# Attention over four batches: the row of maxima is copied after the eighth tile's exponentials, the next batch's first scores are issued after that tile's products

**Trace summary.** How to read it: one execution, slowest core, us unless ns; L and a number is a source line. 1 busy time by engine, 2 the same in 40 slices (tenths; PEclk the granted TensorE clock), 3 DMA queues, 4 the chain that set the end, 5 groups by cost and what they waited for, 6 DMA issues and landing times.

```text
span 331.7 us, 6100 instructions
## 1 busy us (share of the span) xinstructions
PE 281.0 (85%) x2509; PEld 133.8 (40%) x2509; DVE 177.7 (54%) x344; ACT 199.3 (60%) x231; POOL 138.1 (42%) x93
## 2 busy tenths in 40 slices
PE   1889969973489889798788699979999999999974
PEld 1653415241146556465557333233433243225333
DVE  3185265692557577567491854735782165172144
ACT  1133705583848877968739577677478737863720
POOL 1007054258147789776966420422062204230220
PEclk9999959996969999999977999999999999999998
DMA  7999950000000000000000000000100010001001
GB/s 171 278 347 332 202 82 0 1 2 0 0 2 2 0 3 2 2 2 3 0 2 5 0 2 0 0 2 0 32 2 1 2 32 0 3 0 34 0 0 34
DMA packets 17783, 13.11 MB, mean 40 GB/s; under 512 B 7740, under 2 KB 17342, under 8 KB 17756
## 3 DMA queue, kind: packets, MB, share of 16 engines
q1 hardware_dynamic: 13108, 8.27, 11.0%
q10 hardware_dynamic: 4648, 4.46, 4.9%
HBM read 11.68 MB, written 1.05 MB: 38 GB/s over the span
## 4 chain that ended last, share of the span: by engine, by line
PE 55%; POOL 12%; DVE 12%; DMA 9%; issue 7%; ACT 4%; ACTq 0%; POOLq 0%; DVEq 0%
PE ps L1647 17%; POOL xs L1183 10%; DMA xs<-x_dram 9%; PE ps L1627 8%; PE ps L1234 6%; PE ps L1629 4%; PE ps L1425 3%; PE ps L1664 3%; PE ps L1657 3%; PE ps L1442 2%; ACT xs L650 1%; DVE xs L1042 1%; PE ps L1339 1%; PE ps L1449 1%; PE ps L1554 1%
## 5 line engine op out<-in xcount | busy, mean ns | idle before, releaser
L1183 POOL TENSOR_TENSOR xs<-xs 128x1024 f16<-128x1024 f32 x32 | 67.9, 2142 | 30.4 <-ACT xs L592 28.0
L1204 POOL TENSOR_TENSOR xs<-xs 128x1024 f32<-128x1024 f32 x11 | 26.2, 2384 | 61.1 <-DVE xs L1042 61.1
L650 ACT ACTIVATE xs<-ps,b_sb 128x1024 f32<-128x1024 f32 x32 | 33.9, 1111 | 26.4 <-PE ps L1630 26.4
L1042 DVE TENSOR_TENSOR xs<-ps,xs 128x512 f32<-128x512 f32 x30 | 19.3, 685 | 43.9 <-PE ps L1647 33.4
L587 ACT ACTIVATE xs<-ps 128x1024 f16<-128x1024 f32 x32 | 32.9, 1028 | 13.4 <-PE ps L1425 12.9
L853 DVE TENSOR_REDUCE mpart<-ps 128x1 f32<-128x512 f32 x48 | 31.8, 691 | 10.8 <-PE ps L1398 10.7
L1627 PE MATMUL ps<-FA,WA 128*128 128x512 f16 x128 | 33.4, 381 | 2.8 <-ACT xs L650 2.8
L1234 PE MATMUL ps<-xs,G 128*64 128x512 f32 (+1 forms) x160 | 33.7, 559 | 1.5 <-DMA xs<-x_dram 1.5
L592 ACT ACTIVATE xs<-ps 128x1024 f32<-128x1024 f32 x32 | 32.9, 1029 | 0.5 <-POOL xs L1183 0.5
L1647 PE MATMUL ps<-xs,w_sb 128*64 128x512 f32 x128 | 31.1, 604 | 0.0
L1425 PE MATMUL ps<-QA,KA 128*128 128x512 f16 x64 | 20.8, 410 | 7.8 <-ACT QA L574 7.8
(11 more groups left out here) (221 smaller groups left out, 557.7 us busy)
## 6 DMA issues: line engine op xcount, KB each, us to landing
xs<-x_dram ACTq DMA_DIRECT2D x3, 1024.0 KB, 17.1
xs<-x_dram SPq DMA_DIRECT2D x3, 1024.0 KB, 19.2
w1f<-w_dram SPq DMA_DIRECT2D x2, 512.0 KB, 16.6
out_dram<-h_tok SPq DMA_DIRECT2D x3, 256.0 KB
wf_sb<-wf_dram SPq DMA_DIRECT2D x1, 630.0 KB
xs<-x_dram SPq DMA_DIRECT2D x1, 576.0 KB, 8.8
xs<-x_dram ACTq DMA_DIRECT2D x1, 576.0 KB, 11.1
KA<-ktab_dram SPq DMA_DIRECT2D x4, 128.0 KB, 12.4
```

What stands on the lines that cost most here:

```text
L650: nc.scalar.activation(hid(x), banks(2 * (x % 2), 2), ACT.Gelu, bias=b1_sb[:, n:n + 1], scale=1.0 / WSCALE).then_inc(gelu_done, 1)
L1183: nc.gpsimd.tensor_tensor(Plo[:, t % PART_RING, :], P32[:, t % P_RING, :], Phi[:, t % PART_RING, :], ALU.subtract).then_inc(plo_done, 1)
L1204: nc.gpsimd.tensor_tensor(esum, esum, eterm, ALU.add).then_inc(sum_ready, 1)
```

**Old kernel.**

| | before |
|---|---|
| median of 3 runs | 334.02 us (332.31 to 335.26) |
| the profiled execution's own time | 333.51 us |
| its span in the profile | 331.7 us |
| mean granted TensorE clock | 0.956 |
| TensorE busy | 281.0 us, 85% |
| ScalarE busy | 199.3 us, 60% |
| VectorE busy | 177.7 us, 54% |
| GpSimd busy | 138.1 us, 42% |

**Computes.**

```python
attn = jnp.einsum('bse,bte->bst', Q, K) / sqrt_d
...
bias = bias + beta[n] * jnp.cos(two_pi * absdiff / T)
...
scores = jax.nn.softmax(attn + bias[None, :, :], axis=-1)
return jnp.einsum('bst,bte->bse', scores, V)
```

**Change tried.** Three engines' orders change. ScalarE copies the row of maxima of the next batch after tile 7's exponentials and no longer after tile 6's, and takes the exponential for the class key behind the first `Phi` of its own batch. VectorE splits that class key after `normalise` of the batch before. TensorE issues the next batch's first scores after tile 7's high products and tile 6's low products, and no longer ahead of them.

```diff
@@ ScalarE, exponentials(b) @@
                     nc.scalar.activation(Phi[:, t % PART_RING, :], banks(2 * (t % 2), 2), ACT.Exp).then_inc(phi_done, 1)
+                    if b and t == 0:
+                        class_key(b)
...
-                    if t == TILES - 2 and b < B - 1:
+                    if t == TILES - 1 and b < B - 1:
                         row_of_maxima(b + 1)
-                        class_key(b + 1)
                     if t == TILES - 1 and b == B - 2:
                         square(N2, 128, TILES)
@@ VectorE @@
             for b in range(B - 1):
                 if b:
                     normalise(b - 1)
+                    split_class_key(b)
                 tile_maxima(b + 1, 1, 2)
...
-                split_class_key(b + 1)
...
             normalise(B - 2)
+            split_class_key(B - 1)
             class_key_rows(B - 1)
@@ TensorE, attend(b) @@
                             class_key_turn(b + 2)
                             tile_turn(b + 2, 0)
                             tile_turn(b + 2, 1)
-                        first_scores(b + 1)
                 if more:
+                    first_scores(b + 1)
                     scores(b + 1, 1)
                 values_low(b, TILES - 1)
```

**Forecast.** The prediction took ScalarE to bound the work at a change of batch, idling before tile 7's pair. Gains of 0.15 + 0.15 + 0.5 = 0.8 us off 334.02 gave 333.2 us, range 330.2 to 335.6.

**Outcome.** Run time went up by 2.9%.

The change made the kernel slower: 343.78 us median of 4 runs (343.32 to 346.48) against 334.64 us (332.31 to 336.3) for the kernel before beside it, a ratio of 1.0292 with a 95% interval of 1.0242 to 1.0342. All ratios here are of a kernel's fast runs alone, so they are not the quotients of the medians, and in the third experiment they leave out six of ten runs, the profiled one among them.

A forecast was written before the change was run, and what follows sets the result against it.

The forecast's parts named there:

- the sum: Gains at the three changes of batch: 0.15 + 0.15 + 0.5 = 0.8 us off 334.02 us.
- The split, priced at some 0.15 us at each of the first two changes: VectorE's class key split, now ahead of the maxima, eats some 0.15 us of the last products' 0.3 us gain.
- Tile 7's pair in the idle time: ScalarE starts tile 7's pair of exponentials in its idle time, at about 130.4 instead of 132.78 us.
- GpSimd's remainder over 2 us earlier: GpSimd has tile 7's remainder done by about 134.5 us, over 2 us earlier.
- the last products 0.3 us earlier: TensorE's last products of the batch start at about 136.7 instead of 136.98 us, a gain of 0.3 us.
- The class key's scores blocked by the later row: Row copied about 0.85 us later, holding bank 6; TensorE's class key scores start at about 132.9 instead of 132.10 us.
- the first scores 1.5 us later at the first two changes: On TensorE, the next batch's first scores come 1.5 us later at the first two changes of batch.
- The forecast's way to the other side: Later first scores not caught up next batch, GpSimd's remainders starting over 1 us late: about 336.0 us.
- The third change, counted as 0.5 us won: No class key in the way: last products some 1.7 us earlier, next batch's exponentials about 0.3 us; counted 0.5 us.

The follow-up runs named there:

- the third experiment: The changed kernel with each GpSimd subtraction of 1024 columns given as two of 512: 338.78 us median of ten runs, ratio 1.0004 resting on four of them.

**Why the prediction was wrong.**

The forecast was 333.2 us, 0.8 us better than before, with a range of 330.2 to 335.6; the kernel took 343.78 us, 2.9% more (interval 2.4 to 3.4%). The main cause is one term of the sum: the split of the class key on VectorE. The change puts its two small instructions behind the division, where GpSimd runs its subtractions without a gap, and each of them then stood until the GpSimd instruction in progress had ended: 1.51 and 2.04 us at the first change of batch, 1.38 and 2.04 us at the second, instead of 0.17 us each. With the split alone moved ahead of the division, into a gap of GpSimd, the changed kernel took 335.04 us against 335.37 us for the kernel before; with the split alone moved in the kernel before, it took 346.47 us.

- **The split, priced at some 0.15 us at each of the first two changes: the step that failed.** It took 3.55 and 3.42 us there, 3.21 and 3.08 us more than before. In the kernel before each of the two instructions took 0.17 us, but both ran there while GpSimd was idle; the forecast had no term for a VectorE instruction that waits for GpSimd. The trace held the warning: an addition of two SBUF tensors on VectorE, as small as the split, took 1.41 us there while GpSimd was at work and ended within 0.01 us of GpSimd's instruction.
- **What hangs on it.** Behind the split stand the next maxima, the class key's row on TensorE (2.77 us of idle time) and the scores of tile 3, so ScalarE stood idle for 4.88 us ahead of that tile's exponential, against 1.96 us before. At the first change TensorE came out of its pause at a granted clock of 0.50, which lasted 6.3 us (1.00 there in the kernel before).
- **The account.** From tile 3's exponential in one batch to tile 3's in the next, the changed kernel lost 4.16 us at the first change (25.36 against 21.20) and 5.49 us at the second (26.69 against 21.20); with the 0.93 us of the third change below that is 10.58 us, where the profiled spans differ by 10.2 us. Of the 5.49 us, 1.46 us lie between tiles 3 and 4, at the lower clock (3.48 against 2.02 us); 1.48 us from there to the next batch's first exponential, the later first scores; and 2.55 us from that to tile 3. In the changed kernel with the split moved ahead of the division, the three parts are 0.00, +1.47 and -1.39 us. So the later first scores cost next to nothing by themselves, and 5.41 of the 5.49 us go with the place of the split: 1.46 us at the lower clock, and 3.94 us between the first exponential and tile 3, which took 1.39 us of catching up away and added 2.55 us.
- **Tile 7's pair in the idle time, GpSimd's remainder over 2 us earlier, the last products 0.3 us earlier: right.** Counted from the start of tile 6's float32 exponential, the remainder was done 2.35 us earlier and the last products started 0.23 us earlier. That this shortens the kernel is not shown: with the split ahead of the division the last products were as early, but the division started 0.23 us later than before (8.57 against 8.34 us), since the split ahead of it waited for ScalarE, and the period was 21.28 us against 21.20.
- **The class key's scores blocked by the later row, the first scores 1.5 us later at the first two changes: right in kind and nearly in size.** The first scores started 1.67 us later at the first change (5.93 against 4.26 us after tile 6's exponential). The forecast's way to the other side, that they would not be caught up, was not what happened: with the split out of the way, 1.39 of 1.47 us came back within three tiles.
- **The third change, counted as 0.5 us won: wrong in sign.** From tile 3 of the third batch to the last float16 exponential the changed kernel took 0.93 us more (36.96 against 36.03). The last products did start 1.71 us earlier, as forecast, but the first exponential of the fourth batch came 0.66 us later and not 0.3 us earlier (6.70 against 6.04 us after the start of tile 6's float32 exponential). The same kind of wait is in it. The centring of the next layer norm, which used to run in a gap of GpSimd that tile 7's remainder now fills, took 2.06 us instead of 0.69, and that exponential, whose scores were done after some 5.5 us, stood behind the square that waits for the centring. Moving the split ahead of the division did not touch this: there the centring took 2.06 us too, and the stretch 37.37 us. That share was not tested by itself.

The Trainium skill, "SBUF — State Buffer", section "Who interferes with whom", has VectorE share a pair of SBUF ports with GpSimd: a VectorE instruction with two SBUF inputs (against a GpSimd instruction that reads SBUF), or one in a 2-port mode, which a cast can enter, blocks until the GpSimd instruction that holds the pair is done. The durations here agree: 1.38 to 2.04 us beside GpSimd's 2.1 us instructions, 0.54 to 1.07 us beside halves of 1.1 us (first two changes), 0.17 us in a gap. In which mode the cast ran no run here shows, only that it waited.

**What to carry to other kernels.**

For the kinds of VectorE instruction that waited here (a cast within SBUF, an instruction with two SBUF tensors), the price of a small one is about its own time plus the rest of whatever GpSimd is in when it arrives; two in a row behind a busy GpSimd cost up to two GpSimd instructions (3.55 us here, beside instructions of 2.1 us). Before such an instruction is moved, look at what GpSimd does at the new place, and take the price from a row of the same kind of instruction that ran beside GpSimd. In a profile this wait is inside the duration, not in front of it, so compare the longest and the shortest of one shape.

**What the runs showed of the hardware that was not expected.**

- Not every VectorE instruction waits. In the kernels before and after, the maxima over PSUM (0.69 us), the eight steps of the division, which read PSUM and one SBUF tensor (1.63 us together), and a reduction of one SBUF tensor (0.67 us for 512 columns) kept their times beside a busy GpSimd; the cast within SBUF, the addition and the subtraction of two SBUF tensors and the centring with two SBUF tensors did not (timeline of VectorE in the kernel after, third change, where GpSimd is in subtractions until 165.22):

```profile
163.01 0.67 DVE L728 TENSOR_REDUCE stats<-h_tok 128x8 f32<-128x512 f32 x1
163.71 2.06 DVE L730 SCALAR_TENSOR_TENSOR centred<-stats,h_tok 128x512 f32<-128x512 f32 x1
```

  The centring in the kernel before, where GpSimd stood idle from 153.59 to 156.00:

```profile
155.00 0.69 DVE L729 SCALAR_TENSOR_TENSOR centred<-stats,h_tok 128x512 f32<-128x512 f32 x1
```

- Waiting VectorE instructions got in one at a time, at ends of GpSimd's instructions: of two in a row the second waited again for a whole one (2.04 us, and 1.07 us beside halves).
- A pause of TensorE of 2.77 us at the first change was followed by 6.3 us at a granted clock of 0.50; after a pause of the same length at the second change the clock was 0.54 over 3.6 us and 0.98 right behind. In the kernel before with only the split moved behind the division the pause was 3.36 us, and the clock 0.50 in the 5.9 us after it.
